# Interleaving the attention of one batch with the experts or MLP of the other, in a two-layer conditioned transformer

## The edit

The list of stages is written out anew. The units are numbered through both layers (0 to 63), a slot names the unit that it carries or none, and slots stand between pieces of the experts or the MLP. In layer 0 the experts of batch 0 begin after slot 24; slots 25 to 31 stand between their fc2 tiles, and units 29 to 31 between their fc1 chunks. Then come the projection and the norm of batch 1, and its experts, with the units 32 to 36 and 41 to 44 of layer 1 between the fc1 chunks and slots 0 to 6 of layer 1 between the fc2 tiles. The MLP of batch 0 in layer 1 stands among slots 16 to 19, and only the MLP of batch 1 is left behind the last slot. ScalarE's function table is brought in explicit stages (exp or gelu, eleven times in the list). Each batch has its own transposed input for qkv and projection, the staging of the split q and k moves to one buffer, and each token tile's share of the MLP is a stage of its own.

```diff
@@ -70,79 +70,81 @@
 def schedule():
     s = [("heat", 30, 2), ("ada", 0, 0), ("ln", 0, 0), ("warm", 28), ("turn", 0, 0, "a"), ("ln", 0, 1),
          ("qkv", 0, 0, 0, QKV), ("ada", 0, 1), ("warm", 12), ("ada", 0, 2), ("warm", 10), ("turn", 0, 1, "a"),
          ("warm", 5), ("qkv", 0, 1, 0, QKV), ("warm", 14)]
     for u in range(UNIT_LEAD):
-        s += [("max", 0, u)] + ([("ada", 1, u)] if u < 3 else [])
-    for l in range(L):
-        n0 = B * l
-        after = {(4, 3): [("osplit", l, 0)], (5, 0): [("turn", l, 0, "a")], (5, 2): [("proj", l, 0), ("ln", l, 2)],
-                 (7, 0): [("turn", l, 0, "b")]}
-        if l == 0:
-            after[7, 1] = [("gate", 0)]
-        else:
-            after[0, 2] = [("turn", l, 1, "a")]
-            after[0, 3] = [("qkv", l, 1, 0, 1)]
-            after[1, 0] = [("qkv", l, 1, 1, 2)]
-            after[1, 1] = [("qkv", l, 1, 2, 3)]
-            after[1, 2] = [("qkv", l, 1, 3, QKV)]
-        for g in range(B * HG):
-            for k in range(NT):
-                s += [("slot", n0, g, k)] + after.get((g, k), [])
-        s += [("tail", n0, 0), ("tail", n0, 1), ("tail", n0, 2), ("osplit", l, 1)]
-        if l == 0:
-            s += [("fc1", 0, 0, 0, CHH), ("turn", 0, 1, "a"), ("ybias", 0), ("fc2", 0, 0, 0, 2), ("proj", 0, 1), ("ln", 0, 3),
-                  ("fc2", 0, 0, 2, NT), ("fc1", 0, 1, 0, CHH), ("turn", 0, 1, "b"), ("fc2", 0, 1, 0, 2),
-                  ("gate", 1), ("fc2", 0, 1, 2, NT)]
-            s += [("ln", 1, 0), ("fc1", 1, 0, 0, CHH - 1), ("turn", 1, 0, "a"), ("ybias", 1), ("fc1", 1, 0, CHH - 1, CHH),
-                  ("qkv", 1, 0, 0, QKV), ("fc2", 1, 0, 0, NT), ("fc1", 1, 1, 0, 5), ("max", B, 0),
-                  ("fc1", 1, 1, 5, 7), ("max", B, 1), ("fc1", 1, 1, 7, CHH)]
-            for j in range(NT):
-                s += [("max", B, 2 + j), ("fc2", 1, 1, j, j + 1)]
-            s += [("ln", 1, 1)]
-        else:
-            s += [("mlp1", 0, 0, 0, 1), ("turn", 1, 1, "a"), ("proj", 1, 1), ("ln", 1, 3), ("mlp1", 0, 0, 1, CH1),
-                  ("mlp2", 0), ("turn", 1, 1, "b"), ("mlp1", 1, 0, 0, CH1), ("mlp2", 1)]
+        s += [("max", u)] + ([("ada", 1, u)] if u < 3 else [])
+    def slot(l, j, u=None):
+        return ("slot", l, j // NT, j % NT, u)
+    def fc1(b, half, lo, hi):
+        return [("fc1", b, half, c, c + 1) for c in range(lo, hi)]
+    s += [slot(0, j, UNIT_LEAD + j) for j in range(16)]
+    s += [slot(0, 16, 22), slot(0, 17, 23), slot(0, 18, 24), ("osplit", 0, 0), slot(0, 19, 25),
+          ("turn", 0, 0, "a"), slot(0, 20, 26), ("proj", 0, 0), ("ln", 0, 2), slot(0, 21, 27), slot(0, 22, 28), slot(0, 23),
+          ("turn", 0, 0, "b"), ("gate", 0), slot(0, 24), ("gates", 0), ("table", "gelu")]
+    s += fc1(0, 0, 0, 3) + [("max", 29)] + fc1(0, 0, 3, 5) + [("max", 30)]
+    s += fc1(0, 0, 5, 7) + [("max", 31)] + fc1(0, 0, 7, 9) + [("turnmax", 15), ("ybias", 0), ("table", "exp")]
+    s += [("fc2", 0, 0, 0, 1), slot(0, 25), ("fc2", 0, 0, 1, 2), slot(0, 26), ("fc2", 0, 0, 2, 3), slot(0, 27),
+          ("fc2", 0, 0, 3, 4), ("table", "gelu")]
+    s += fc1(0, 1, 0, 9) + [("table", "exp"), ("heads",)]
+    s += [("fc2", 0, 1, 0, 2), slot(0, 28), ("fc2", 0, 1, 2, 4), ("ln", 1, 0), slot(0, 29), slot(0, 30), slot(0, 31)]
+    s += [("tail", 0, 0), ("tail", 0, 1), ("tail", 0, 2)]
+    s += [("turn", 1, 0, "a"), ("osplit", 0, 1), ("qkv", 1, 0, 0, 3), ("turn", 0, 1, "a"), ("qkv", 1, 0, 3, QKV),
+          ("proj", 0, 1), ("ln", 0, 3), ("turn", 0, 1, "b"), ("gate", 1), ("gates", 1), ("table", "gelu"), ("ybias", 1)]
+    s += fc1(1, 0, 0, 1) + [("max", 32)] + fc1(1, 0, 1, 3) + [("max", 33)] + fc1(1, 0, 3, 5) + [("max", 34)]
+    s += fc1(1, 0, 5, 7) + [("max", 35)] + fc1(1, 0, 7, 9) + [("max", 36), ("table", "exp")]
+    s += [("fc2", 1, 0, 0, 1), slot(1, 0, 37), ("fc2", 1, 0, 1, 2), slot(1, 1, 38), ("fc2", 1, 0, 2, 3), slot(1, 2, 39),
+          ("fc2", 1, 0, 3, 4), slot(1, 3, 40), ("table", "gelu")]
+    s += fc1(1, 1, 0, 2) + [("max", 41)] + fc1(1, 1, 2, 4) + [("max", 42)] + fc1(1, 1, 4, 6) + [("max", 43)]
+    s += fc1(1, 1, 6, 8) + [("max", 44)] + fc1(1, 1, 8, 9) + [("table", "exp")]
+    s += [("fc2", 1, 1, 0, 1), slot(1, 4, 45), ("fc2", 1, 1, 1, 2), slot(1, 5, 46), ("fc2", 1, 1, 2, 3), slot(1, 6, 47),
+          ("fc2", 1, 1, 3, 4), ("turnmax", 23), ("ln", 1, 1), slot(1, 7), slot(1, 8), slot(1, 9),
+          ("turn", 1, 1, "a"), ("qkv", 1, 1, 0, 3), slot(1, 10), ("qkv", 1, 1, 3, QKV)]
+    s += [slot(1, j) for j in range(11, 16)] + [("tail", 1, 0), ("tail", 1, 1), ("tail", 1, 2)]
+    s += [("osplit", 1, 0), ("max", 48), ("max", 49), ("turn", 1, 0, "a"), ("max", 50), ("proj", 1, 0), ("ln", 1, 2),
+          ("max", 51), ("max", 52), ("max", 53), ("turn", 1, 0, "b"), ("table", "gelu")]
+    s += [("mlp1", 0, 0, 0, 2), ("max", 54), ("mlp1", 0, 0, 2, 4), ("max", 55), ("mlp1", 0, 0, 4, CH1), ("table", "exp")]
+    s += [slot(1, 16, 56), ("mlp2", 0, 0, 1), slot(1, 17, 57), ("mlp2", 0, 1, 2), slot(1, 18, 58), ("mlp2", 0, 2, 3),
+          slot(1, 19, 59), ("mlp2", 0, 3, 4), slot(1, 20, 60), slot(1, 21, 61), slot(1, 22, 62), slot(1, 23, 63)]
+    s += [slot(1, 24), ("turnmax", 31)] + [slot(1, j) for j in range(25, 32)]
+    s += [("tail", 1, 0), ("tail", 1, 1), ("tail", 1, 2), ("table", "gelu"), ("osplit", 1, 1), ("turn", 1, 1, "a"),
+          ("proj", 1, 1), ("ln", 1, 3), ("turn", 1, 1, "b"), ("mlp1", 1, 0, 0, CH1), ("mlp2", 1, 0, NT)]
     return s
 SCHED = schedule()
 LATE0, LATE1 = 10, 6
 LATE_FROM = 8
+UNITS = B * NH
+SLOTS = B * HG * NT
 PIECES = (((0, 2), (2, 4), (4, HC)), tuple((c, c + 2) for c in range(0, HC, 2)))
-PIECES_AT = (((0, 1), (0, 3), (1, 1), (1, 3)), ((1, 3), (2, 0), (2, 2), (3, 0)))
+PIECES_AT = ((0, 1), (0, 3), (1, 1), (1, 3))
 def pieces_after(stage):
-    if stage[0] == "qkv" and stage[2] == 0 and stage[4] == QKV:
-        return [(B * stage[1], piece) for piece in range(len(PIECES[0]))]
...
     return []
 def unit_of(stage):
-    u = stage[2] if stage[0] == "max" else NT * stage[2] + stage[3] + UNIT_LEAD if stage[0] == "slot" else None
-    return u if u is not None and u < B * NH else None
+    return stage[1] if stage[0] == "max" else stage[4] if stage[0] == "slot" else None
 def maxima_of(u):
...
@@ -163,17 +176,41 @@
...
+PV, DONE = [None] * len(SCHED), [None] * len(SCHED)
+def after_slots():
+    waiting, ended = [], []
+    for i, stage in enumerate(SCHED):
+        if stage[0] == "slot":
+            _, l, g, k, _ = stage
+            if waiting:
+                PV[i] = waiting.pop()
+            waiting.append((B * HG * l + g, k))
+            if k and ended and k < 3:
+                DONE[i] = (ended[-1], k)
+                if k == 2:
+                    ended.pop()
+            if PV[i] and PV[i][1] == NT - 1:
+                ended.append(PV[i][0])
+        elif stage[0] == "tail":
+            if stage[2] == 0:
+                PV[i] = waiting.pop()
+                ended.append(PV[i][0])
+            else:
+                DONE[i] = (ended[-1], stage[2])
+                if stage[2] == 2:
+                    ended.pop()
+    assert not waiting and not ended
...
@@ -332,8 +378,8 @@
         stN = sb("stN", [P, NT, 100], BF16)
         rest = sb("rest", [P, NT, CR])
         oN = [sb(f"oN{b}", [P, NT, C]) for b in range(B)]
-        hT = {"a": [sb("hTa", [P, N])] * B, "b": [sb(f"hTb{b}", [P, N]) for b in range(B)]}
-        hS = {"a": [sb("hSa", [ROWS, N], BF16)] * B, "b": [sb(f"hSb{b}", [ROWS, N], BF16) for b in range(B)]}
+        hT = {buf: [sb(f"hT{buf}{b}", [P, N]) for b in range(B)] for buf in "ab"}
+        hS = {buf: [sb(f"hS{buf}{b}", [ROWS, N], BF16) for b in range(B)] for buf in "ab"}
         Qs = [sb(f"Qs{b}", [P, HC, N], BF16) for b in range(B)]
         Ks = [sb(f"Ks{b}", [P, HC, N], BF16) for b in range(B)]
         stage1 = sb("stage1", [P, 3 * N + 9 * N // 2])
...
@@ -353,7 +399,7 @@
         onesb = prob[:, 0:N // 2].bitcast(BF16)
         qkf, qkp = [], []
-        for place in (prob, stage1, prob, big):
+        for place in (prob, stage1, stage1, stage1):
             qkf.append(place[:, 0:3 * N].rearrange("p (c n) -> p c n", c=3))
             qkp.append(place[:, 3 * N:3 * N + 9 * N // 2].bitcast(BF16)
                        .rearrange("p (c i n) -> p c i n", c=3, i=PARTS))
...
@@ -931,6 +971,11 @@
                                         gate_rows(l, b, 2, 2), ALU.mult).then_inc(s_free, 1)
                     dve.wait_ge(s_free, s_at + NT // 2)
                     link(V.tensor_tensor(x[:, b], x[:, b], attn[:, :, :], ALU.add))
+                elif kind == "heads":
+                    dve.wait_ge(ld_w[1], 16 * LATE1)
+                    dve.wait_ge(w_split, 4)
+                    heads_innermost(1, False)
+                    heads_innermost(1, True)
                 elif kind == "gate":
                     b = stage[1]
...
                                     ALU.mult).then_inc(cw_ready, 1)
...
-                        heads_innermost(1, False)
```

(140 more changed lines are left out.)

20 lines of the change are left out of this document (8 added, 12 removed).

## The program it belongs to

```python
def layer0(x, c):                    # x (2, 512, 144), c (2, 144); 16 heads of 9; 4 experts, top 2
    sh_msa, sc_msa, g_msa, sh_mlp, sc_mlp, g_mlp = split(silu(c) @ w_adaln + b_adaln, 6)
    h = ln(x) * (1 + sc_msa) + sh_msa
    q, k, v = heads(h @ w_qkv + b_qkv)
    attn = softmax(q @ k.T * 9 ** -0.5)
    x = x + g_msa * ((attn @ v) @ w_proj + b_proj)
    xf = ln(x) * (1 + sc_mlp) + sh_mlp
    topk_logits, topk_idx = top_k(xf @ w_gate, 2)
    cw = scatter(softmax(topk_logits), topk_idx)
    hmid = gelu(einsum('tc,ech->eth', xf, w1) + b1)       # hidden 576, all 4 experts
    moe = einsum('te,etc->tc', cw, einsum('eth,ehc->etc', hmid, w2) + b2)
    return x + g_mlp * moe

def layer1(x, c):                    # the same attention, then one dense MLP (144 -> 576 -> 144)
    x = x + gate_a * attention(ln(x) * (1 + scale_a) + shift_a)
    h = ln(x) * (1 + scale_f) + shift_f
    return x + gate_f * (gelu(h @ w_fc1 + b_fc1) @ w_fc2 + b_fc2)

layer1(layer0(x, cond), cond)
```

## Baseline

| | before |
|---|---|
| time, median of 3 (lowest to highest) | 418.53 us (416.56 to 419.19) |
| profiled execution, time / span | 417.5 us / 415.8 us |
| granted TensorE clock, mean | 0.95 |
| TensorE matmul busy | 360.9 us (87%) |
| VectorE busy | 295.4 us (71%) |
| ScalarE busy | 220.0 us (53%) |
| chain that ended last | TensorE 56%, VectorE 29%, ScalarE 4% |

### Its profile

The page is one execution under the profiler, slowest core; times in us unless marked ns, Lnnn a source line. Parts: engine busy times, 40 slices in busy tenths (PEclk is TensorE's granted clock), DMA queues, the critical chain, the costliest instruction groups (busy, mean ns, idle before and its releaser), DMA issues.

```text
span 415.8 us, 6236 instructions
## 1 busy us (share of the span) xinstructions
PE 360.9 (87%) x2051; PEld 156.5 (38%) x2051; DVE 295.4 (71%) x835; ACT 220.0 (53%) x441; POOL 112.3 (27%) x206
## 2 busy tenths in 40 slices
PE   7798878989868888999999978878988889788996
PEld 4453112222223232685846625412232223122555
DVE  7973868999988833373498167795999998942733
ACT  1344147778865874406254220334877776686330
POOL 5319995886766200000000001101122122110000
PEclk9999759999999988999999999956999999999999
DMA  7057955439000000000002540000444000000001
GB/s 213 6 170 186 228 99 131 120 113 309 4 3 0 3 0 0 2 0 2 0 2 74 162 113 1 3 0 0 153 98 102 2 2 1 3 0 0 2 1 58
DMA packets 26474, 24.62 MB, mean 59 GB/s; under 512 B 7765, under 2 KB 21898, under 8 KB 26442
## 3 DMA queue, kind: packets, MB, share of 16 engines
q1 hardware_dynamic: 19418, 21.63, 18.6%
q0 software_dynamic: 4576, 1.73, 2.8%
q10 hardware_dynamic: 2448, 0.85, 0.8%
HBM read 16.10 MB, written 7.94 MB: 58 GB/s over the span
## 4 chain that ended last, share of the span: by engine, by line
PE 56%; DVE 29%; ACT 4%; DMA 4%; issue 4%; SPq 2%; DVEq 0%; ACTq 0%
DVE nmax L1021 15%; PE bank L1234 12%; PE bank L1376 8%; PE bank L1405 7%; PE bank L1360 7%; PE bank L1415 5%; PE bank L1386 3%; ACT prob L1184 3%; PE bank L1438 2%; PE bank L1293 2%; PE bank L1363 2%; DVE hN L729 1%; DVE hN L769 1%; SPq L500 1%; DMA Qs<-mT 1%
## 5 line engine op out<-in xcount | busy, mean ns | idle before, releaser
L1021 DVE TENSOR_REDUCE nmax<-bank 128x1 f32<-128x512 f32 x256 | 165.0, 683 | 34.8 <-PE bank L1405 33.5
L1184 ACT ACTIVATE prob<-bank 128x512 f32<-128x512 f32 x256 | 135.0, 598 | 53.6 <-PE bank L1415 45.5
L1405 PE MATMUL bank<-Ks,Qs 54*128 54x512 bf16 x256 | 79.5, 410 | 30.9 <-DVE nmax L1021 28.6
L644 POOL DMA_DIRECT2D Qs<-mT x48 | 26.6, 556 | 224.9 <-ACT mT L1191 224.2
L1415 PE MATMUL bank<-Qs,Ks 56*128 56x512 bf16 x256 | 70.3, 405 | 9.0 <-ACT prob L1184 5.6
L1234 PE MATMUL bank<-prob,Va 128*32 128x512 f32 x512 | 72.5, 640 | 0.2
L1405 PEld LDWEIGHTS bank<-Ks,Qs 54*128 54x128 bf16 x256 | 18.7, 94 | 106.7 <-DVE nmax L1021 78.4
L1169 ACT ACTIVATE big<-bank 128x512 f32<-128x512 f32 (+1 forms) x46 | 27.5, 597 | 57.9 <-PE bank L1363 57.7
L1376 PE MATMUL bank<-w,big 128*128 128x144 f32 (+1 forms) x320 | 43.8, 303 | 0.4 <-DVE nmax L1021 0.4
L1376 PEld LDWEIGHTS bank<-w,big 128*128 128x128 f32 (+1 forms) x320 | 37.5, 189 | 5.8 <-DVE nmax L1021 1.0
L1360 PE MATMUL bank<-hTb,w 128*128 128x512 f32 x72 | 37.0, 595 | 0.0
(11 more groups left out here) (174 smaller groups left out, 428.8 us busy)
## 6 DMA issues: line engine op xcount, KB each, us to landing
Ks<-qk_parts SPq DMA_DIRECT2D x24, 112.0 KB
Qs<-qk_parts SPq DMA_DIRECT2D x24, 112.0 KB
qk_parts<-prob SPq DMA_DIRECT2D x4, 384.0 KB, 3.0
mod<-modulation SPq DMA_DIRECT2D x5, 288.0 KB, 5.6
w<-in_L_cond_w_dram SPq DMA_DIRECT2D x3, 432.0 KB, 5.9
w<-in_L_cond_w_dram SPq DMA_DIRECT2D x4, 288.0 KB, 3.2
qk_parts<-prob SPq DMA_DIRECT2D x4, 256.0 KB, 2.7
Ks<-qk_parts SPq DMA_DIRECT2D x4, 224.0 KB
```

The lines of the kernel that those rows point to most:

```text
L644: pool.dma_start(Qs[n % B][HALF * r + MROW:HALF * r + SROWS, h // 2, :], mT[r * MPARTS * NT:(r + 1) * MPARTS * NT, pair % 2, :])\
L1021: V.tensor_reduce(nmax[:, half, r * NT + k:r * NT + k + 1], bank[:, :], AX.X, ALU.max, negate=True).then_inc(s_free, 1)
L1184: A.activation(probs[:, k % 2, j, :], bank[:, :], ACT.Exp, scale=SCALE).then_inc(t_free, 1)
L1405: M.matmul(bank[:, :], Qs[n % B][rows, c, tile * P:(tile + 1) * P], Ks[n % B][rows, c, :], start=True, stop=True).then_inc(s_full, 1)
```

## Measured

Run time went up by 22.0%.

| | before | after |
|---|---|---|
| time, median (lowest to highest) | 418.86 us (416.56 to 419.35) | 515.78 us (509.29 to 520.34) |
| ratio of the undisturbed runs (95% interval) | | 1.2199 (1.2139 to 1.2258) |
| span of the profiled execution | 415.8 us | 517.6 us |
| granted TensorE clock, mean | 0.95 | 0.855 |
| TensorE matmul busy, idle | 360.9 us, 54.9 us | 402.1 us, 115.5 us |

The change makes the kernel 22% slower. Some executions of a kernel are slower, at a lower granted clock, and the profiled execution after is one of them; the others, here called undisturbed, took 509.3 and 511.9 us, and ratios are taken from such runs alone. The matmul records are 2051 in both. Of the 101.8 us by which the profiled span grew, 60.6 us are idle time of TensorE, and 41.2 us are longer matmul time at the lower clock.

What follows compares the result with a forecast made beforehand. VectorE was taken to pace slots with a unit, TensorE to bound the experts. 418.5 us less 27 us of gain plus 47 us of cost gave 438 us; a little over a third was kept for overlap: 425 us, range 403 to 441.

Steps and rivals of the forecast that it cites:

- The sum: Whole kernel: 418.5 us less 27 us of gain plus 47 us of cost, 438 us.
- The price of the chain that is bare behind layer 0's slots: After layer 0's slots: second batch's projection and norm (VectorE 9.4 us) lose their cover; with the turns around it, 11 us.
- 6 us for the gate, the bias sum and five units: Behind that bare norm: gate, bias sum and five units queue on VectorE, costing 6 us.
- 22 us from filled gaps: Where experts end and layer 1 begins: slots fill that stretch and the 15 us ahead, winning 22 of 47 us.
- 5 us from tiles beside slots: Some 13 fc2 or MLP tiles beside a slot win about 0.4 us each, 5 us.
- 5.26 us as four token tiles: In the experts, TensorE bound: 5.26 us taken as the four tiles of one fc2 half.
- The MLP of batch 0 among slots: Layer 1: the MLP leaves the norm's shadow at the end for bound slots, costing 9 us there.
- the chain beside units 48 to 53: Layer 1: units 48 to 53, with projection and norm beside them, leave TensorE idle for about 16 us.
- the end would keep its length: End of the kernel: it keeps its length although the MLP of batch 0 moves among the slots.
- The 5 us for the first gate and the swap of ScalarE's function table: The first gate and table swap cost 5 us.
- a little over a third: Share of the listed net loss that was kept, as costs overlap more than the list shows; gives 425 us.

## Looking back

### Why the prediction was wrong

The forecast was 425 us (403 to 441), with a chance of 0.55 for slower by over 1%. The side was the likelier one, the size was not: the loss is 22%, about 92 us. The main cause is that the serial chains of one batch (norm, split, transfer) stand bare. TensorE waits 32.0 us for split results ahead of a turn and 15.7 us for transfers of q and k, against 3.3 and 0.3 us before, and the matmuls are idle 47.7 of 89 us in the two stretches where such chains stand. Putting the parts of the new order back one after the other accounts for 77 of the 92 us. The sum had set 27 us of gain against 47 us of cost, and then kept only a third of the difference; the runs show no gain and 92 us of cost.

- The price of the chain that is bare behind layer 0's slots was too low. That the projection and the norm of the second batch lose their cover was the right mechanism. Its price, 11 us, and 6 us for the gate, the bias sum and five units behind it, make 17 us; the runs show 28. In the 45 us behind the last slot of layer 0 the matmuls are busy 21.4 us. I had counted one norm; there are two (layer 1's batch 0 and layer 0's batch 1), the splits of q and k between them, then the gate, the bias sum and the first unit, all on VectorE one behind the other. With layer 0's experts and slots put back in the old manner (and all but the last half of batch 1's experts taken out from among the slots) the kernel went from 471.4 to 446.3 us by its fastest run: 25 us, or 28 us by the ratios to the kernel before on each chip.
- The gain, 22 us from filled gaps and 5 us from tiles beside slots, was not there, and this could be read from the profile before. I had put the 22 us as won in the 47 us from the end of the experts to the first slots of layer 1. TensorE was busy in 38.4 of them, and in 78.9 of the 81 us ahead:

```profile
162.00:243.00 81.00, 78.93 (x418) 50.98 (x419) 46.42 (x172) 29.76 (x53) 0.00 (x0) 1.00 0.15 41
243.00:290.00 47.00, 38.41 (x185) 16.57 (x183) 33.40 (x90) 14.59 (x29) 4.36 (x8) 0.82 0.04 9
...
270.00:280.00 10.00, 7.15 (x29) 1.24 (x29) 9.79 (x35) 4.12 (x8) 1.08 (x2) 0.58 0.00 0
280.00:290.00 10.00, 8.52 (x37) 2.71 (x32) 5.20 (x18) 3.77 (x8) 1.09 (x2) 0.56 0.00 0
```

  So 8.6 us were idle there. The last 20 us ran at 0.57 of the full clock with 15.7 us busy, which at the full clock would be 8.9 us: some 7 us more, an estimate from these rows. That makes some 15 us in all, against the 22. The Trainium skill, "Perfetto Trace Analysis", section "Optimization Strategy", says that a kernel with several regimes may gain from interleaving them. Here the runs show no gain: with the second batch's chains kept beside other work and pieces still interleaved the kernel took 446.3 us in its fastest run, and with no interleaving in the same code 432.0 us.
- An fc2 tile was mis-sized. I read 5.26 us as four token tiles; a float32 matmul has two records there, and it is two tiles. One tile takes 2.80 us, about as long as a slot. I had put 5 us as won by 13 tiles beside slots, 0.4 us each; a slot with its unit and a tile take 5.62 us together, as much as one behind the other.
- The MLP of batch 0 among slots and the chain beside units 48 to 53, put at 9 and 16 us, cost 21 us together (492.4 to 471.4 us with that part put back): near the 25 us of the sum. That the end would keep its length held: 35.6 us against 34 us. The 5 us for the first gate and the swap of ScalarE's function table were not measured by themselves; of eleven table loads of 1.28 us one lies on the chain that ended last.
- The deferral wasn't seen at all. Small work that VectorE has put aside doesn't go on in a slot that carries no unit, and the new list has such slots just behind the norm and the qkv whose results are wanted next. With it done at once the kernel took 492.4 us, about 16 us less. The code says this plainly: the helper is called behind reductions and in fc2 and mlp2 only.
- The half clock was not in the sum. The granted clock was 0.72 from 370 to 380 us and 0.50 (1.2 of 2.4 GHz) from 380 to 410 us; TensorE had stood idle from 373.3 to 388.3 us. With filler matmuls in the idle stretches the clock was 0.96 and the time 7 us less. The Trainium skill, "TensorE: Matmul & The Clock Gate", section "Why this matters for your kernels", warns of just such idle gaps between bursts; this trace agrees.
- I took "a little over a third" of my own sum of +20 us, because costs overlap (425 us is in fact a third of it). Nothing in the rows showed that overlap, and the bare chains are serial: each step waits for the one before.

In parts by the ratios, times 417 us: deferral 16 us; the MLP and its chains among layer 1's slots 21 us; the crossing in layer 0 28 us; what is left of the interleaving 12 us; and 15 us for the old order of stages in the new code, of which no cause was shown. The last three rest on the fastest run alone of one or both of their kernels, and these runs had different clocks, so they are rough.

### What to carry to other kernels

Before stages are interleaved, subtract: an interleaving can win the idle time of the bound engine in the stretch that it fills, and what a low clock costs there, as an upper bound. And it takes the shadow away from whatever serial chain stood there. List for each such chain (norm, split, transfer) what runs beside it in the new order, and price it bare if the answer is nothing. Where small work advances only as a side effect of other stages, look for stages in the new order that no longer drive it.

### What was not expected of the hardware

Nearly the same order of TensorE's instructions as before (one group of transposes swapped with its neighbour in each layer), from the new code, ran at a mean granted clock of 0.885 to 0.928, against 0.938 to 0.954 of the kernel before on the same chip, and its times spread from 432 to 448 us, against 416.5 to 418.7 us. Between 360 and 400 us its profile shows 0.53 with the matmuls busy 36.1 of 40 us. Up to 360 us it was 6.4 us behind the kernel before, at the end 26.1 us. VectorE's order differs from unit 22 on (two steps of small work behind a reduction in place of one, in the last ten units of layer 0 and the last sixteen of layer 1), and the time is lost behind these units; whether this is enough to change the clock wasn't tried.
